# Activation tables loaded by name around the norms of a two-layer hybrid network

### What does this kernel compute?

```python
x = x + gla(layernorm(x))             # gated linear attention
x = x + ffn(layernorm(x))             # network, first pass
x = x + ssm(layernorm(x))             # linear recurrence
x = x + ffn(layernorm(x))             # network, second pass, same weights
x = x + topk_attention(layernorm(x))  # index scores, top 96 keys, attention
...

def layernorm(x, eps=1e-5):
    return (x - mean(x)) / sqrt(var(x) + eps)

def ffn(x):
    h = silu(x @ w1.T * w1s) * (x @ w2.T * w2s)   # 128 -> 512
    h = gelu(h @ h1.T * h1s)                      # 512 -> 512
    h = gelu(h @ h2.T * h2s)                      # 512 -> 512
    return h @ w3.T * w3s                         # 512 -> 128
```

### What does the change do?

A call that loads a named table stands ahead of each norm (ahead of its waits), ahead of the gelus of each half, again behind a norm that lies among the gelus, and at the end of halves 0 to 2 for silu. In `topk_front` the load by name moves from behind the last norm to the top. No activation, wait or other engine's work is changed.

```diff
             def norm_spread(k, r):
+                if k != L_TOPK or r == 0:
+                    act.preload_act_table_set("natural_log_exp_and_others")
                 for u in range(2):
                     act.wait_ge(ln_var, norm_index(k, r) + u + 1)
                     own = chunk(xn, 2 * r + u)
@@
                     fn(a_dt, log_dt[:], ACT.Exp).then_inc(ss_a, 1)
                     act.wait_ge(ss_a, 2)
                     fn(a_dec, a_neg, ACT.Exp, scale=-1.0).then_inc(ss_a, 1)
+                act.preload_act_table_set("gelu_and_others")
                 for q in range(4 * NM):
                     m, sc = q % 4, (h1s, h2s)[q // 8]
                     act.wait_ge(f_hid, 16 * R + q + 1)
@@
                             norm_square(L_FFN1, R - 1)
                         elif q == 10:
                             norm_spread(L_FFN1, R - 1)
+                            act.preload_act_table_set("gelu_and_others")
+                if R < 3:
+                    act.preload_act_table_set("silu_and_others")
@@
             def topk_front():
 
+                act.preload_act_table_set("natural_log_exp_and_others")
                 norm_square(L_TOPK, 1)
                 for k in range(4):
                     piece(0, k)
                 norm_spread(L_TOPK, 1)
-                act.preload_act_table_set("natural_log_exp_and_others")
                 for k in range(4, 7):
                     whole_piece(0, k)
```

### Where does the old version spend its time?

One profiled execution on the slowest core, in us unless ns is written; L12 is line 12 of the kernel. 1 busy time (PEld: TensorE's weight loads), 2 busy tenths in 40 slices (PEclk: granted clock), 3 DMA queues, 4 the chain that ended last, 5 costly groups with the idle time before them and its releaser, 6 DMA issues. The chain is left out here.

```text
span 1191.7 us, 19721 instructions
## 1 busy us (share of the span) xinstructions
PE 980.9 (82%) x6618; PEld 715.8 (60%) x6618; DVE 817.9 (69%) x1756; ACT 700.6 (59%) x1742; POOL 579.9 (49%) x612
## 2 busy tenths in 40 slices
PE   6659998899798987488889888898888877887786
PEld 3258885666555643255666566666676766676444
DVE  2367755564554538798988799988878988833246
ACT  2762223645655655467666676866776667655455
POOL 2000001442332414777777777777777777777000
PEclk8778998999898996578778776988988888887898
DMA  7000001000000003933353333333133332341000
GB/s 234 30 1 1 2 1 41 0 1 1 1 1 0 1 1 72 236 71 73 83 118 68 70 80 86 69 69 68 44 64 70 69 68 51 59 104 39 4 1 35
DMA packets 74483, 62.08 MB, mean 52 GB/s; under 512 B 31440, under 2 KB 59024, under 8 KB 73872
## 3 DMA queue, kind: packets, MB, share of 16 engines
q1 hardware_dynamic: 58512, 36.43, 13.2%
q0 software_dynamic: 15872, 24.41, 9.8%
HBM read 52.65 MB, written 8.13 MB: 51 GB/s over the span
## 5 line engine op out<-in xcount | busy, mean ns | idle before, releaser
L716 POOL DMA_INDIRECT gathered_rows<-key_table,idx_T x496 | 490.2, 988 | 184.0 <-issue 150.6
L731 PE MATMUL bank<-index_k_hi,index_q 128*128 128x512 f32 (+5 forms) x160 | 79.7, 501 | 35.4 <-ACT index_relu L1552 13.4
L1071 PE MATMUL bank<-ident,rotated_rows 128*96 128x128 f32 x512 | 93.8, 315 | 4.4 <-DVE rotated_rows L2081 4.4
L1569 ACT ACTIVATE turned_rows<-bank 96x512 f32<-96x512 f32 x128 | 74.2, 580 | 36.3 <-PE bank L1071 36.2
L1580 ACT ACTIVATE probs<-probs,attn_columns 128x208 f32<-128x208 f32 x128 | 59.5, 465 | 61.1 <-DVE attn_columns L2099 60.4
L2081 DVE TENSOR_TENSOR rotated_rows<-gathered_rows,rank_rope 128x384 f32<-128x384 f32 x128 | 70.9, 554 | 32.7 <-DMA gathered_rows<-key_table,idx_T 32.0
L2049 DVE SCALAR_TENSOR_TENSOR index_sums<-index_relu,iw,index_sums 128x512 f32<-128x512 f32 (+5 forms) x120 | 77.7, 648 | 19.2 <-ACT index_relu L1552 14.7
L685 POOL CAST ffn_x_hi<-xn 128x512 fp32r<-128x512 f32 x8 | 5.7, 722 | 169.6 <-DVE xn L1776 166.0
L1552 ACT ACTIVATE index_relu<-bank 128x512 f32<-128x512 f32 (+5 forms) x160 | 76.5, 495 | 19.5 <-PE bank L731 18.7
L1575 ACT ACTIVATE probs<-masked_scores,attn_columns 128x208 f32<-128x208 f32 x128 | 59.5, 465 | 33.9 <-DVE attn_columns L2094 27.4
L2058 DVE MAX8 top<-index_sums 128x8 f32<-128x96 f32 (+15 forms) x64 | 78.2, 1222 | 1.2
(11 more groups left out here) (281 smaller groups left out, 2597.6 us busy)
## 6 DMA issues: line engine op xcount, KB each, us to landing
gathered_rows<-key_table,idx_T POOLq DMA_INDIRECT x496
q_window_in<-q_l SPq DMA_DIRECT2D x64, 64.0 KB
q_picked_in<-q_g SPq DMA_DIRECT2D x64, 64.0 KB
h<-in_h SPq DMA_DIRECT2D x2, 1024.0 KB, 7.7
q_l<-rotated SPq DMA_DIRECT2D x8, 256.0 KB
q_g<-rotated SPq DMA_DIRECT2D x8, 256.0 KB
q_lat<-q_latent_sb SPq DMA_DIRECT2D x8, 256.0 KB
q_window_in<-q_lat SPq DMA_DIRECT2D x16, 128.0 KB
```

Of the source, the lines that this page charges most:

```text
L716: pool.indirect_dma_start(out=G[b][:, q, :], out_offset=None, in_=key_table[0:index_width(i), :], in_offset=bass.IndirectOffsetOnAxis(ap=i ...
L731: return pe.matmul(out_, lhsT, rhs, start=start, stop=stop, **kw)
L1071: last = pe.transpose(bank[2][0:ROW, j * P:(j + 1) * P], GR[n % 2][:, j, :], ident[:])
L1569: fn(GT[n % 2], bank[2][0:ROW, :], ACT.Copy).then_inc(a_gts, 1)
```

### How long did it take before?

| | us |
|---|---|
| median of 3 runs | 1194.75 (1188.77 to 1202.99) |
| the profiled execution, its own time | 1193.78 |
| its span | 1191.7 |
| busy: PE, DVE, ACT, POOL | 980.9, 817.9, 700.6, 579.9 |
| mean granted clock of TensorE | 0.855 |

### What was predicted before the run?

TensorE was taken to pace a serial stretch, with ScalarE's table loads delaying gelus in its loop. Terms 11.2 + 2.4 + 6.0 + 5.0 = 24.6 us, less 3 for new waits, perhaps some front clock, taken as 23: 1172 us, range 1163 to 1185.

### Faster or slower?

Run time went down by 1.5%.

| | before | with the change |
|---|---|---|
| median of 10 runs each, us | 1196.12 (1188.77 to 1203.36) | 1179.79 (1169.87 to 1182.43) |
| ratio | | 0.9848, 95% interval 0.9808 to 0.9888 |
| the profiled execution: its time, its span, us | 1193.78, 1191.7 | 1179.50, 1177.4 |
| ScalarE busy, us, and instructions | 700.6, 1742 | 672.3, 1720 |

The account below looks back on a forecast made before the run.

Parts of the forecast that it names:

- the waits for gelus, 11.2 us: Network halves: TensorE's four waits for gelus, 3.4 us at most, nearly all go, each shorter than the 3.85 us won.
- the two waits of 1.2 us for the normalized columns: TensorE's waits for normalized columns: two of 1.2 us go, 2.4 us in the sum.
- 6.0 us in the front: Selection front: of TensorE's one 7.9 us wait for normalized columns, 6.0 us go.
- 3 us for new small waits in the loop: Same loop of TensorE and ScalarE: new small waits keep 3 us of the gain.
- 5 us back from the clock: Behind each of the two 3.4 us waits, about 2.5 us of lost full-clock work comes back, 5 in all.
- a little clock in the front: Selection front: a shorter pause may spare a little clock there; no size given.
- attention gives back 30 us: Strongest opposing case: the 690 us of attention behind start in another phase or at lower clock, lose 30 us, giving 1202 us.

### Why was the prediction right, and which terms were off?

The forecast was 1172 us, 23 us less than before, with a range of 1163 to 1185; measured were 1179.8 against 1196.1, by the ratio of the means 18.2 us less (ratio 0.9848, 0.9808 to 0.9888). Direction and main mechanism held; the gain was taken a quarter too large, and nearly all of that is one term, the clock.

**The main cause.** ScalarE stands in TensorE's loop, and each logarithm and each exponential of the norms loaded its own table, 1.28 us each. Loading the table that holds both, once per norm, takes 22 of 39 loads out of its queue (28.3 us of busy time), and the stretches where they stood became 18.3 us shorter. With the front's load alone moved, the front took 11.5 us for 17.9 and the kernel ran at 0.9926 (0.9882 to 0.9971). With the halves alone changed, they were 11.8 us shorter, at 0.9877 (0.9809 to 0.9944). The two add up to the 18.3 us of the full change. Naming the gelu and silu tables took out no load: ten such loads before, ten after. The Trainium skill, "ScalarE: Activation LUTs", section "Table sets: the hidden batching unit", says that a logarithm and an exponential behind it need one load, since one set holds both. In the kernel before the trace shows otherwise, 28 loads around 28 such instructions; it holds only once that set is asked for by name.

**Right: the waits for gelus, 11.2 us, would go.** They are gone, all four. (The forecast called the gelu that a group waits for three groups back; by the program it is four, and no term hangs on that.) A norm is 3.98 us shorter (9.18 to 5.20 us from its first load to the next gelu), and the longest of those waits was 3.4. The Trainium skill, "ScalarE: Activation LUTs", section "What ACT_TABLE_LOAD costs", puts a switch at about 2.66 us, the load and a drain behind it. The load of 1283 ns agrees with this case's trace; the drain does not show in it, since three switches less saved 3.98 us, 1.33 us each.

**Right: the two waits of 1.2 us for the normalized columns would go.** They are gone.

**Right: 6.0 us in the front.** Measured 6.45: the 7.9 us wait is 1.5. Four of its five loads went, and the fifth lies in a wait of ScalarE (3.62 us of it are left).

**Undersized: 3 us for new small waits in the loop.** They came to 4.4 us. With the gelus on time, TensorE reaches the last projection of halves 1 and 2 while VectorE is still behind: it waits 1.29 and 1.49 us for remainders (5.5 us in both halves, 1.1 before). GpSimd's and VectorE's work for the next half's input stood in front of them: with that work put behind the last gelu the two waits were 0.30 and 0.28 us, and part of the time came back as a longer wait for the addition to `x` (0.85 to 1.79 us).

**Wrong: 5 us back from the clock.** I took the half-speed stretch behind each of the two 3.4 us waits as gone with the wait. It cost 3.4 us of full clock each time before and costs 3.4 now, at the same two places, the ends of halves 1 and 2. The new waits of 1.3 and 1.5 us, with two matmuls between them, are enough: the granted clock falls from 1.00 to 0.50 1.1 us into the second, stays there for 6.8 us, and the next half begins with its matmuls at 0.63 us and not 0.39. What came back is about 0.4 us: in the two half-speed stretches TensorE was busy 11.9 us before and is busy 11.2 now, and half of the difference is what the lower clock no longer costs. With unused matmuls in exactly the new pauses the clock stayed at 1.00 and halves 1 to 3 took 4.6 us less. So nearly the 5 us were there, but held by the next waits in line. This is the step that failed. It also explains half 3: its wait for a gelu, 1.7 us, is gone, and it is only 0.3 us shorter, since it begins at half speed.

**Not seen: a little clock in the front.** The sum was 24.6 less 3, or 21.6 us; the further 1.4 that make 23 were for the clock behind the shorter pause of the front. From the first index matmul to attention the granted clock was 0.63 for 0.66 and the stretch took 44.3 us for 43.9.

**Left out.** The terms that the forecast named add up to less than was measured. In the halves two waits for the state of the recurrence (0.6 us) went too, the small waits at the silus are 0.4 us less, and TensorE is busy 1.7 us less, the 0.4 us of clock among them. With the waits for gelus and columns, less the 4.4 us of new ones, that is the 11.8 us of the halves to within 0.1. Where the other 1.3 us of busy time lie was not separated; the first matmul behind a wait takes 0.50 us for 0.39 in the rows, and there are fewer waits.

**Not borne out: attention gives back 30 us.** In two profiles of each kernel attention took 665.4 and 669.0 us before, 669.1 and 666.1 with the change. The first pair of profiles differs by 14.3 us in span for 18.3 us in the stretches of the change; the second pair differs by 23.8 (1195.5 and 1171.7). That is scatter of the rest.

**Open.** Whether the further 4.6 us reach the end that the halves gained in two variants of the changed kernel, the one with the pauses filled by unused matmuls and the one with the next half's input worked off last. Their ratios, 0.9841 (0.9774 to 0.9907) and 0.9829 (0.9747 to 0.9910), can't be told from 0.9848, and attention took 672.6 and 674.8 us in their single profiles, more than in the others. That could be scatter or something given back; no run here decides it.

### What carries over to other kernels?

Count the table loads in the trace: where a logarithm and an exponential alternate, each may bring its own, and naming one table that holds both takes them out; naming a table that was loaded at that place anyway took out nothing here. Price a shorter queue by the waits that it releases, then ask which engine is next late: here VectorE, whose pauses cost the gain on the clock again. Where the total scatters by 1%, compare the starts of the same instructions: stretches that repeat to 0.1 us show a gain that ten runs of the whole only bracket.

### What did the runs show that I had not expected?

Two short pauses with two matmuls between them, 1.3 us and the first 1.1 us of the next, brought the granted clock down just as a single wait did that had lasted 2.5 us by then, and for as long: 6.8 us at half speed, 3.4 us of full clock lost, in both cases. And the fall is not fixed by the program: with the next input last, the pauses of 0.3, 0.3 and 1.8 us led to 0.58 over the first 4 us of half 2 and to 1.00 at the start of half 3. The Trainium skill, "TensorE: Matmul & The Clock Gate", section "What's actually happening", says that the clock gate has two levels and that how busy TensorE has been recently decides between them. The rows agree: the granted clock reads 0.50 or 1.00 but for the step in which it changes, matmuls that follow one another take 0.63 or 0.39 us, and unused matmuls in the pauses kept it at 1.00.
